# A factorization machine on gathered embeddings: the order of work around the start of its second layer

## The chip, the cores and the metric

The kernel runs on all 8 cores of one Trainium2 chip, each with its own eighth of the batch; the cores don't talk to each other. The metric is the device time of the slowest core in microseconds (us). Of the kernel before there are three timed executions, median 122.92 us (122.72 to 122.99), and one profiled execution of 123.13 us.

## The reference

39 tables give each of 512 samples 39 embeddings of 16 numbers. A compressed interaction network of two layers works on them, then a small dense network.

```python
def _cin_layer(x0, xk, W, b):
    out = jnp.einsum('bhd,bmd,shm->bsd', xk, x0, W) + b[None, :, None]
    return jax.nn.relu(out)

e = jnp.stack([tbl_0[ids[:, 0]], ..., tbl_38[ids[:, 38]]], axis=1)   # (512, 39, 16)
x1 = _cin_layer(e, e, W1, b1)       # W1 (128, 39, 39)
x2 = _cin_layer(e, x1, W2, b2)      # W2 (128, 128, 39)
z = jnp.concatenate([x1.sum(-1), x2.sum(-1)], axis=-1)
h = jnp.concatenate([z, dense_ctx], axis=1)          # 272
h = jnp.maximum(h @ W_top1 + b_top1, 0.0)            # 512
h = jnp.maximum(h @ W_top2 + b_top2, 0.0)            # 256
y = h @ W_top3
```

## The kernel before, in words

**Tiling.** A core has 64 samples. They are worked in three parts of 16, 16 and 32 samples (`E`), called part 0, 1 and 2 here. With the 16 numbers of an embedding a part has 256, 256 or 512 columns, that is 2, 2 and 4 tiles of 128 columns; two tiles are a pair, so part 0 is pair 0, part 1 is pair 1, and part 2 is pairs 2 and 3.

**Gather and turn.** GpSimd issues 20 indirect DMAs, 5 for each of the first two parts and 10 for the last (L322, in portions `GATHERS`). VectorE spreads the gathered rows with a mask (`set_apart`, L380, the masked copy, two halves of a part), and TensorE turns them with 32 small matmul records of 16 or 32 columns (`turn`, L582). ScalarE casts the result to its high part and VectorE subtracts it for the low part (`x_high_part`, `x_low_part`), both rows of `x_split`.

**Layer 1** of a part: TensorE repeats rows of `x_split` with a selection (`repeat`, L597); repeat 0 becomes the first factor (ScalarE, `first_factor`), repeats 1 to 7 are multiplied with it by VectorE (`product`, L398), and each product goes through a matmul with W1 (`layer1`, L607). Then VectorE adds the bias b1 and takes the relu (`finish_x1`, L404, which waits for `small_in`, the loads of b1 and b2), ScalarE casts `x1_high`, VectorE subtracts `x1_low` (L409). `scalars` and `copy_scalars` put x0 into the shape in which layer 2 uses it.

**Layer 2** goes over pairs, over 10 groups g of 4 fields, and over the 2 tiles (halves) of a pair: 80 banks, named (pair, g, half). A bank is three matmuls of 512 columns (384 in the last group): high by high, high by low, low by high (L647, L648, L651). W2 is split likewise: ScalarE casts `w2_high` piece by piece, VectorE subtracts `w2_low` (`w2_low_piece`, L371), one piece for each group; group g of pair 0 waits for piece g. Each of the four fields of a bank is then scaled by x0 and summed, either by VectorE out of PSUM (`add_bank`, L430 and L428), or by ScalarE (`scale_bank`, L543), whose results GpSimd sums (L344). The last two pieces of work of a pair are a fold of GpSimd's sums and `finish_x2` on VectorE.

**Order.** All five engines' instructions are written by hand. Layer 1 of parts 1 and 2 is strung between the banks: `layer1_behind(at)` is called behind each pair of banks, at = 10 x pair + g, and tables (`TURN_AT`, `FIRST_AT`, `SECOND_AT`, `X1_AT`) say what comes where. So for part 1, the product j stands behind group j + 1 and its matmul behind group j + 2. `EARLY = 3` pieces of the low part of W2 stand in layer 1 of part 0, behind the products in `W2_LOW_AT`; the seven others stand behind groups 0 to 6 of pair 0. Part 1 is turned before the first bank of layer 2; its masked copy stands before x1 of part 0 on VectorE. SP issues loads in order: ids, selection, fold, W1, then (once the gathers of part 0 are in) the ten pieces of W2, then b1 and b2, then (once the gathers of the last part are in) the weights of the dense network.

**The end.** The dense network has 4 matmuls of p2 by two halves (L724), a relu on VectorE for each half (L499), 8 matmuls in 16 records for the second layer (L732), which wait for both relus, two relus (L503), and the last layer (L737).

Of the kernel before, what the change touches and what calls it, by code (L numbers as in the profile page):

```python
# [85 lines left out]
OPENS = [next(b for b in ACT_ORDER if b[0] == pair and b[2] == half) for pair in range(PAIRS) for half in range(2)]  # L86
POOL_ORDER = [bank for bank in ACT_ORDER if bank not in OPENS]
SCALED_RING = 6  
APART1_AT = 6  
EARLY = 3  # L90
LOADS_EARLY = 0
W2_LOW_AT = (3, 4, 5)

H1, H2 = 512, 256
O1, O2 = H1 // P, H2 // P
# [3 lines left out]

GATHERS = (5, 0, 5)
TURN_AT = (None, -1, 8)
FIRST_AT = (None, 0, 10)
SECOND_AT = (None, 1, 11)
LAG = (None, 1, 1)
X1_AT = tuple(at if at is None else at + L1_TILES - 1 + lag for at, lag in zip(SECOND_AT, LAG))
# [8 lines left out]
def build(nc, args, out):  # L115
# [4 lines left out]
    with ExitStack() as ctx:  # L120
# [168 lines left out]
        @block.sync  # L289
        def _(sp):  # L290
            sp.dma_start(ids_sb[:], ids.rearrange("p (k n) -> p k n", k=2)).then_inc(ids_in, 16)
            sp.dma_start(select_raw[:], select).then_inc(select_in, 16)
            sp.dma_start(fold_sb[:], fold).then_inc(fold_in, 16)
            sp.dma_start(w1_fwd_sb[:], w1_fwd).then_inc(w1_in, 16)
            sp.dma_start(w1_bwd_sb[:], w1_bwd).then_inc(w1_in, 16)
            for n in range(GROUPS):
                if n == LOADS_EARLY:
                    sp.wait_ge(gathered[0], 16 * FH[0])
                sp.dma_start(w2_raw[:, pieces(n)], w2[:, pieces(n)]).then_inc(w2_in[n], 16)
            sp.dma_start(b1_sb[:], b1).then_inc(small_in, 16)  # L300
            sp.dma_start(b2_rep[:], bass.AP(b2.tensor, 0, [[0, P], [1, S]])).then_inc(small_in, 16)
            sp.wait_ge(gathered[LAST], 16 * FH[LAST])
            sp.dma_start(dense_sb[:], dense_t).then_inc(mlp_in, 16)
            sp.dma_start(wt1_z_sb[:], wt1_z.rearrange("(k p) n -> p k n", p=P)).then_inc(mlp_in, 16)
            sp.dma_start(wt1_d_sb[:], wt1_d).then_inc(mlp_in, 16)
            sp.dma_start(wt2_sb[:], wt2.rearrange("(k p) n -> p k n", p=P)).then_inc(mlp_in, 16)
            sp.dma_start(bt2_sb[:], bass.AP(bt2.tensor, 0, [[1, P], [P, O2]]), allow_slow_non_contiguous=True).then_inc(mlp_in, 16)
            sp.dma_start(wt3_sb[:], bass.AP(wt3.tensor, 0, [[1, P], [P, O2]]), allow_slow_non_contiguous=True).then_inc(mlp_in, 16)

            sp.wait_ge(y_ready, 1)  # L310
            sp.dma_start(out.rearrange("b o -> o b"), y_sb[:]).then_inc(y_out, 16)
            sp.wait_ge(y_out, 16)

        @block.gpsimd
        def _(pool):
# [13 lines left out]
            pool.wait_ge(x_turned, 1)  # L329
            for n in range(ROWS[1], ROWS[2]):  # L330
                gather(1, n)
            pool.wait_ge(x1_ready, 1)
            for n in range(ROWS[LAST], ROWS[LAST] + GATHERS[0]):
                gather(LAST, n)

# [24 lines left out]
        def _(dve):  # L360
# [110 lines left out]
            for j in range(L1_TILES):  # L471
                product(0, j)
                if j in W2_LOW_AT:
                    w2_low_piece(W2_LOW_AT.index(j))
                if j == APART1_AT:
                    set_apart(1)
            finish_x1(0)
            x1_low_part(0)
            x_low_part(1)
            for pair, g, half in L2_ORDER:  # L480
                if (pair, g, half) == DVE_ORDER[0] or g == 0 and half == 0:
                    dve.wait_ge(x0_ready, CHUNK_OF[pair] + 1)
                if (pair, g, half) in DVE_ORDER:
                    add_bank((pair, g, half))
                if half == 0:
                    continue
                if pair == 0 and g == GROUPS - EARLY:
                    pool_x1(0)
                if pair == 0 and g < GROUPS - EARLY:
                    w2_low_piece(EARLY + g)  # L490
                if pair > 0 and g == 2:
                    finish_x2(pair - 1)
                layer1_behind(pair * GROUPS + g)
# [15 lines left out]
        def _(act):  # L509
# [47 lines left out]
            nc.scalar.copy(act_first[:], zero[:])  # L557
            x_high_part(0)
            first_factor(0)
            for n in range(GROUPS):  # L560
                w2_high_piece(n)
            copy_scalars(0)
            x1_high_part(0)
            x_high_part(1)
            for pair, g, half in L2_ORDER:
                if g == 0 and half == 0:
                    act.wait_ge(x0_ready, CHUNK_OF[pair] + 1)
                if (pair, g, half) in ACT_ORDER:
                    scale_bank((pair, g, half))
                if half == 1:  # L570
                    layer1_behind(pair * GROUPS + g)

        @block.tensor
        def _(pe):
# [128 lines left out]
            for j in range(L1_TILES):  # L703
# [2 lines left out]
                    repeat(0, j + len(rep_bank))  # L706
                if j == L1_TILES - 2:
                    scalars(0)
                if j == L1_TILES - 1:
                    turn(1)  # L710
            for n, (pair, g, half) in enumerate(L2_ORDER):
                layer2(n)
                if half == 0:
                    continue
                if pair > 0 and g == 6:
# [10 lines left out]
                last.then_inc(h1_made, 1)  # L726
            for bank in (2, 3, 7):
                wait_read(last_in(bank))
            pe.wait_ge(h1_ready, 2)
            for o in range(O2):  # L730
                for k in range(O1):
                    last = nc.tensor.matmul(h2_bank[o], wt2_sb[:, k, o * P:(o + 1) * P], h1[:, k, :],  # L732
                                            start=(k == 0), stop=(k == O1 - 1))
                last.then_inc(h2_made, 1)
            for o in range(O2):
                pe.wait_ge(h2_ready, o + 1)
                last = nc.tensor.matmul(y_bank, wt3_sb[:, o:o + 1], h2[:, o, :], start=(o == 0), stop=(o == O2 - 1))  # L737
# [82 lines left out]
```

## Time and profile before

| | us |
|---|---|
| median of 3 timed runs | 122.92 |
| profiled execution, its own time | 123.13 |
| span of core 6, the slowest, in it | 121.3 |
| spans of the other cores | 118.4 to 120.6 |
| TensorE (PE) busy on core 6 | 98.4 (81%) |
| VectorE (DVE) busy | 81.3 (67%) |
| GpSimd (POOL) busy | 69.9 (58%) |
| ScalarE (ACT) busy | 57.2 (47%) |

The profile is of one execution; what lies around its span is 1.8 us. PE is TensorE's matmul row, PEld its weight loads, SPq the queue of SP. Names in rows leave out digits, so `x_low<-x,x_high` at L409 is x1's low part, `w_low` is `w2_low`, and `x<-banks,b_sb` is x1. Times in a row are the start and the duration in us; matmuls overlap, so the distance from start to start says how fast they go.

### The profile page before, as it was taken

The page shows a single profiled execution, that of the slowest core. Times are in us where ns is not written, and L with a number is a line of the kernel's source. Part 1 is how long each engine was busy: PE and PEld are TensorE (multiplying, and loading weights), DVE is VectorE, ACT ScalarE, POOL GpSimd, SP SyncE. Part 2 cuts the span into 40 slices and gives each one's busy share as a digit, 9 for nine tenths or more (in the row PEclk, how much of TensorE's full clock was granted, in tenths as well). Part 3 has the DMA queues.
Part 4 walks back from the last instruction along what each step waited for, and adds up shares of the span by engine and source line. Part 5 has one row for each costly group of instructions (what it writes and reads, how often), then busy time and mean ns, then how long its engine had stood idle before and what let it go on. Part 6 is the DMA issues. An engine that isn't in the chain of part 4 may idle for free.

```text
span 121.3 us, 1627 instructions; the slowest of 8 cores (118.4 to 121.3 us)
## 1 busy us (share of the span) xinstructions
PE 98.4 (81%) x470; PEld 77.0 (63%) x470; DVE 81.3 (67%) x220; ACT 57.2 (47%) x189; POOL 69.9 (58%) x65
## 2 busy tenths in 40 slices
PE   0000769879978996999999999779999999995793
PEld 0000758678855764798567676468888888885691
DVE  3024147455299999988897455599989799896201
ACT  4000066811833544346953745837776877730000
POOL 1771077037316779848393784892998979880000
PEclk9999999975699999999999999999999999998555
DMA  3680699501000010650000000000000000000000
GB/s 31 157 233 20 205 210 305 158 0 8 5 5 3 3 8 3 191 171 0 0 5 0 0 0 3 0 0 0 8 0 0 3 0 0 0 0 0 0 5 0
DMA packets 4424, 5.28 MB, mean 44 GB/s; under 512 B 1564, under 2 KB 2652, under 8 KB 4415
## 3 DMA queue, kind: packets, MB, share of 16 engines
q1 hardware_dynamic: 3775, 5.01, 15.2%
q0 software_dynamic: 640, 0.17, 1.5%
q8 instruction: 4, 0.07, 0.2%
q14 instruction: 5, 0.04, 0.1%
HBM read 5.17 MB, written 0.00 MB: 43 GB/s over the span
## 4 chain that ended last, share of the span: by engine, by line
PE 60%; DVE 17%; DMA 10%; issue 6%; POOL 3%; SPq 1%; ACT 1%; DVEq 0%
PE banks L647 13%; PE banks L651 12%; PE banks L648 12%; PE banks L607 8%; DMA w_bwd_sb<-in_w_bwd 7%; PE banks L582 5%; DVE acc L430 5%; DMA emb<-in_tables,rows_sb 3%; POOL emb L322 3%; PE banks L732 3%; DVE emb_apart L380 3%; DVE prod L398 2%; PE banks L597 2%; PE banks L660 2%; PE banks L724 2%
## 5 line engine op out<-in xcount | busy, mean ns | idle before, releaser
L344 POOL TENSOR_TENSOR part<-part,scaled 128x512 f32<-128x512 f32 (+1 forms) x34 | 43.9, 1292 | 20.3 <-ACT scaled L543 17.4
L543 ACT ACTIVATE scaled<-banks,x 128x128 f32<-128x128 f32 x133 | 37.2, 375 | 22.9 <-PE banks L651 22.1
L430 DVE SCALAR_TENSOR_TENSOR acc<-banks,x,acc 128x128 f32<-128x128 f32 x131 | 36.1, 339 | 2.4 <-PE banks L651 2.4
L647 PE MATMUL banks<-w_high,x_high 128*128 128x512 f32 (+1 forms) x80 | 33.3, 416 | 0.5 <-ACT x_high L530 0.5
L651 PE MATMUL banks<-w_high,x_low 128*128 128x512 f32 (+1 forms) x80 | 31.9, 399 | 0.8 <-DVE x_low L409 0.8
L648 PE MATMUL banks<-w_low,x_high 128*128 128x512 f32 (+1 forms) x80 | 31.9, 399 | 0.0
L322 POOL DMA_INDIRECT emb<-in_tables,rows_sb x20 | 19.4, 971 | 15.8 <-PE banks L582 5.6
L607 PE MATMUL banks<-prod,w_sb 117*128 117x256 f32 (+1 forms) x42 | 18.4, 527 | 3.1 <-DVE prod L398 3.1
L647 PEld LDWEIGHTS banks<-w_high,x_high 128*128 128x128 f32 x80 | 15.6, 195 | 5.3 <-issue 1.2
L582 PE MATMUL banks<-fold_sb,emb_apart 128*40 128x16 f32 (+1 forms) x96 | 7.4, 230 | 13.7 <-DVE emb_apart L380 13.6
L651 PEld LDWEIGHTS banks<-w_high,x_low 128*128 128x128 f32 x80 | 15.5, 194 | 4.6 <-DVE x_low L409 1.2
L648 PEld LDWEIGHTS banks<-w_low,x_high 128*128 128x128 f32 x80 | 15.6, 195 | 3.0 <-issue 0.2
L582 PEld LDWEIGHTS banks<-fold_sb,emb_apart 128*40 128x40 f32 x96 | 7.0, 162 | 14.6 <-issue 12.8
L398 DVE TENSOR_TENSOR prod<-first,banks 117x256 f32<-117x256 f32 (+1 forms) x21 | 10.4, 504 | 6.1 <-PE banks L597 3.9
L597 PE MATMUL banks<-x_split,select_sb 104*117 104x256 f32 (+1 forms) x24 | 13.4, 582 | 1.1 <-DVE x_split L388 1.1
L607 PEld LDWEIGHTS banks<-prod,w_sb 117*128 117x128 f32 x42 | 8.0, 222 | 7.4 <-DVE prod L398 3.9
L543 ACT ACTIVATE part<-banks,x 128x128 f32<-128x128 f32 x32 | 9.0, 383 | 6.4 <-PE banks L651 6.4
L371 DVE TENSOR_TENSOR w_low<-w_raw,w_high 128x512 fp32r<-128x512 f32 (+1 forms) x10 | 9.2, 920 | 0.0
L518 ACT CAST x_split<-banks 40x256 fp32r<-40x256 f32 (+1 forms) x3 | 1.3, 436 | 14.1 <-PE banks L582 14.1
L597 PEld LDWEIGHTS banks<-x_split,select_sb 104*117 104x117 f32 x24 | 5.2, 230 | 3.4 <-issue 2.6
L513 ACT CAST w_high<-w_raw 128x512 fp32r<-128x512 f32 (+1 forms) x10 | 5.8, 608 | 1.5 <-DMA w_raw<-in_w 1.4
L430 DVE SCALAR_TENSOR_TENSOR acc<-banks,x,b_rep 128x128 f32<-128x128 f32 x8 | 2.8, 344 | 4.6 <-PE banks L651 4.6
(45 smaller groups left out, 65.2 us busy)
## 6 DMA issues: line engine op xcount, KB each, us to landing
w_raw<-in_w SPq DMA_DIRECT2D x9, 256.0 KB, 6.3
wt_z_sb<-in_wt_z SPq DMA_DIRECT2D x1, 512.0 KB
wt_sb<-in_wt SPq DMA_DIRECT2D x1, 512.0 KB
w_fwd_sb<-in_w_fwd SPq DMA_DIRECT2D x1, 409.5 KB
w_bwd_sb<-in_w_bwd SPq DMA_DIRECT2D x1, 409.5 KB
select_raw<-in_select SPq DMA_DIRECT2D x1, 396.5 KB
emb<-in_tables,rows_sb POOLq DMA_INDIRECT x20, 2.9
w_raw<-in_w SPq DMA_DIRECT2D x1, 192.0 KB, 7.2
```

Of the source, the lines that this page charges most:

```text
L322: nc.gpsimd.indirect_dma_start(out=emb[:, n, :], out_offset=None, in_=tables, in_offset=bass.IndirectOffsetOnAxis(ap=rows_sb[:, n:n + 1], ...
L344: nc.gpsimd.tensor_tensor(part[:, t, 0:width], part[:, t, 0:width], scaled[:, (n - 1) % SCALED_RING, 0:width], ALU.add).then_inc(part_adde ...
L371: nc.vector.tensor_tensor(w2_low[:, pieces(n)], w2_raw[:, pieces(n)], w2_high[:, pieces(n)].bitcast(F32), ALU.subtract).then_inc(w2_low_re ...
L398: nc.vector.tensor_tensor(prod[:, n % PROD_RING, 0:WIDTH[c]], first[:, COLS[c]], factor, ALU.mult).then_inc(prod_ready, 1)
L430: nc.vector.scalar_tensor_tensor(acc[:, odd, t, :], src, scalar, b2_rep[:] if opens and k == 0 else acc[:, odd, t, :], ALU.mult, ALU.add). ...
L543: last = nc.scalar.mul(dst[:, k * S:(k + 1) * S], l2_dst(bank)[:, k * S:(k + 1) * S], x0[:, t, m:m + 1])
L582: last = nc.tensor.matmul(turned(c)[:, d * E[c]:(d + 1) * E[c]], emb_apart[:, c, :, d], fold_sb[:, FOLD[E[c]]], start=True, stop=True)
L597: nc.tensor.matmul(rep_bank_of(c, i), select_sb[:, i * L1_ROWS:(i + 1) * L1_ROWS], x_split[:, COLS[c]], start=True, stop=True).then_inc(re ...
L607: nc.tensor.matmul(x1_bank[:, 0:WIDTH[c]], w1_sb[:, j, :], prod[:, n % PROD_RING, 0:WIDTH[c]], start=(j == 0), stop=(j == L1_TILES - 1)).t ...
L647: nc.tensor.matmul(dst, x1_high[:, tile], w2_high[:, cols], start=True, stop=False)
L648: nc.tensor.matmul(dst, x1_high[:, tile], w2_low[:, cols], start=False, stop=False)
L651: nc.tensor.matmul(dst, x1_low[:, tile], w2_high[:, cols], start=False, stop=True).then_inc(l2_made, 1)
```

## The change

Seven edits. The order of instructions changes on every engine but GpSimd, where one wait changes.

- Part 1 is turned behind bank (0, 0, 0) of layer 2, no longer ahead of it (`TURN1_BEHIND`); its first factor and scalars stand behind bank (0, 0, 1) (`FIRST1_BEHIND`).
- On VectorE, x1 and x1's low part of part 0 stand ahead of the masked copy of part 1.
- GpSimd's first portion of gathers of the last part waits for the turning of part 1 (`x_turned` 2), no longer for x1.
- b1 and b2 are loaded ahead of W2.
- Five low pieces of W2 stand in layer 1 of part 0 (behind products 2 to 6), two behind bank (0, 0, 0), three behind groups 1 to 3. The reduction of x1 of part 0 (`pool_x1`) moves with them from group 7 to group 5.
- ScalarE casts seven high pieces, then x0's scalars and x1's high part, then three high pieces (`HIGHS_FIRST`).
- The second dense layer goes over the first half of h1 for both outputs, which waits for the first relu alone, then over the second half.

```diff
-APART1_AT = 6  
-EARLY = 3
+EARLY = 5
-W2_LOW_AT = (3, 4, 5)
+W2_LOW_AT = (2, 3, 4, 5, 6)
+HIGHS_FIRST = 7
-TURN_AT = (None, -1, 8)
-FIRST_AT = (None, 0, 10)
+TURN_AT = (None, None, 8)
+FIRST_AT = (None, None, 10)
+TURN1_BEHIND = (0, 0, 0)
+FIRST1_BEHIND = (0, 0, 1)
@@ SP
             sp.dma_start(w1_bwd_sb[:], w1_bwd).then_inc(w1_in, 16)
+            sp.dma_start(b1_sb[:], b1).then_inc(small_in, 16)
+            sp.dma_start(b2_rep[:], bass.AP(b2.tensor, 0, [[0, P], [1, S]])).then_inc(small_in, 16)
             for n in range(GROUPS):
...
-            sp.dma_start(b1_sb[:], b1).then_inc(small_in, 16)
-            sp.dma_start(b2_rep[:], bass.AP(b2.tensor, 0, [[0, P], [1, S]])).then_inc(small_in, 16)
@@ GpSimd
-            pool.wait_ge(x1_ready, 1)
+            pool.wait_ge(x_turned, 2)
@@ VectorE
-                if j == APART1_AT:
-                    set_apart(1)
             finish_x1(0)
             x1_low_part(0)
-            x_low_part(1)
+            set_apart(1)
...
+                if (pair, g, half) == TURN1_BEHIND:
+                    w2_low_piece(EARLY)
+                    w2_low_piece(EARLY + 1)
+                if (pair, g, half) == FIRST1_BEHIND:
+                    x_low_part(1)
...
-                if pair == 0 and g < GROUPS - EARLY:
-                    w2_low_piece(EARLY + g)
+                if pair == 0 and 1 <= g < GROUPS - EARLY - 1:
+                    w2_low_piece(EARLY + 1 + g)
@@ ScalarE
-            for n in range(GROUPS):
+            for n in range(HIGHS_FIRST):
                 w2_high_piece(n)
             copy_scalars(0)
             x1_high_part(0)
+            for n in range(HIGHS_FIRST, GROUPS):
+                w2_high_piece(n)
@@ TensorE
-                if j == L1_TILES - 1:
-                    turn(1)
             for n, (pair, g, half) in enumerate(L2_ORDER):
                 layer2(n)
+                if (pair, g, half) == TURN1_BEHIND:
+                    turn(1)
+                if (pair, g, half) == FIRST1_BEHIND:
+                    repeat(1, 0)
+                    scalars(1)
...
-            pe.wait_ge(h1_ready, 2)
-            for o in range(O2):
-                for k in range(O1):
-                    last = nc.tensor.matmul(h2_bank[o], wt2_sb[:, k, o * P:(o + 1) * P], h1[:, k, :],
-                                            start=(k == 0), stop=(k == O1 - 1))
-                last.then_inc(h2_made, 1)
+            for k_half in range(2):
+                pe.wait_ge(h1_ready, k_half + 1)
+                for o in range(O2):
+                    for k in range(k_half * O1 // 2, (k_half + 1) * O1 // 2):
+                        last = nc.tensor.matmul(h2_bank[o], wt2_sb[:, k, o * P:(o + 1) * P], h1[:, k, :],
+                                                start=(k == 0), stop=(k == O1 - 1))
+                    if k_half == 1:
+                        last.then_inc(h2_made, 1)
```

TensorE from the last layer-1 matmul of part 0 to the second bank of layer 2, before (L582 is the turn of part 1, L647 to L651 a bank, L597 and L617 part 1's first repeat and scalars):

```order
L607 MATMUL banks<-prod,w1_sb 128x256
L582 MATMUL banks<-fold_sb,emb_apart 40x16 x16
L647 MATMUL banks<-w2_high,x1_high 128x512
L648 MATMUL banks<-w2_low,x1_high 128x512
L651 MATMUL banks<-w2_high,x1_low 128x512
L647 MATMUL banks<-w2_high,x1_high 128x512
L648 MATMUL banks<-w2_low,x1_high 128x512
L651 MATMUL banks<-w2_high,x1_low 128x512
L597 MATMUL banks<-x_split,select_sb 117x256
L617 MATMUL banks<-select_sb,x_split 128x40 x2
```

The same place after, where the lines stand 10 further down:

```order
L617 MATMUL banks<-prod,w1_sb 128x256
L657 MATMUL banks<-w2_high,x1_high 128x512
L658 MATMUL banks<-w2_low,x1_high 128x512
L661 MATMUL banks<-w2_high,x1_low 128x512
L592 MATMUL banks<-fold_sb,emb_apart 40x16 x16
L657 MATMUL banks<-w2_high,x1_high 128x512
L658 MATMUL banks<-w2_low,x1_high 128x512
L661 MATMUL banks<-w2_high,x1_low 128x512
L607 MATMUL banks<-x_split,select_sb 117x256
L627 MATMUL banks<-select_sb,x_split 128x40 x2
```

One bank has moved ahead of the turn; the rest keeps its place.

VectorE from the last product of part 0 to the second bank that it sums, before (L398 product, L380 masked copy, L404 x1, L409 x1's low part, L388 x's low part, L430 and L428 a bank, L371 a low piece):

```order
L398 TENSOR_TENSOR prod<-first,banks 117x256
L380 TENSOR_TENSOR emb_apart<-emb,fold_sb 128x40x8 x2
L404 TENSOR_SCALAR x1<-banks,b1_sb 128x256
L409 TENSOR_TENSOR x1_low<-x1,x1_high 128x256
L388 TENSOR_TENSOR x_split<-banks,x_split 40x256
L430 SCALAR_TENSOR_TENSOR acc<-banks,x0,b2_rep 128x128
L428 TENSOR_SCALAR acc<-banks,x0 128x128
L430 SCALAR_TENSOR_TENSOR acc<-banks,x0,acc 128x128 x2
L371 TENSOR_TENSOR w2_low<-w2_raw,w2_high 128x512
L430 SCALAR_TENSOR_TENSOR acc<-banks,x0,b2_rep 128x128
```

And after, with lines 2 further down:

```order
L400 TENSOR_TENSOR prod<-first,banks 117x256
L373 TENSOR_TENSOR w2_low<-w2_raw,w2_high 128x512
L406 TENSOR_SCALAR x1<-banks,b1_sb 128x256
L411 TENSOR_TENSOR x1_low<-x1,x1_high 128x256
L382 TENSOR_TENSOR emb_apart<-emb,fold_sb 128x40x8 x2
L432 SCALAR_TENSOR_TENSOR acc<-banks,x0,b2_rep 128x128
L430 TENSOR_SCALAR acc<-banks,x0 128x128
L432 SCALAR_TENSOR_TENSOR acc<-banks,x0,acc 128x128 x2
L373 TENSOR_TENSOR w2_low<-w2_raw,w2_high 128x512 x2
L390 TENSOR_TENSOR x_split<-banks,x_split 40x256
L432 SCALAR_TENSOR_TENSOR acc<-banks,x0,b2_rep 128x128
```

x1 and its low part have moved ahead of the masked copy, x's low part behind bank (0, 0, 0) and two low pieces. A third place on VectorE is groups 4 and 5 of pair 0, before:

```order
L430 SCALAR_TENSOR_TENSOR acc<-banks,x0,acc 128x128 x4
L371 TENSOR_TENSOR w2_low<-w2_raw,w2_high 128x512
L398 TENSOR_TENSOR prod<-first,banks 117x256
L430 SCALAR_TENSOR_TENSOR acc<-banks,x0,acc 128x128 x4
L371 TENSOR_TENSOR w2_low<-w2_raw,w2_high 128x512
L398 TENSOR_TENSOR prod<-first,banks 117x256
```

And after, the same two groups, without pieces and with the reduction:

```order
L432 SCALAR_TENSOR_TENSOR acc<-banks,x0,acc 128x128 x4
L400 TENSOR_TENSOR prod<-first,banks 117x256
L432 SCALAR_TENSOR_TENSOR acc<-banks,x0,acc 128x128 x4
L417 TENSOR_REDUCE p1<-x1 128x16
L400 TENSOR_TENSOR prod<-first,banks 117x256
```

## Rows read from the trace of the kernel before

**Rows 1.** Stretches of core 6: window, length, each engine's busy us, clock, DMA share, GB/s

```profile
0.00:12.00 12.00, 0.00 (x0) 0.00 (x0) 2.90 (x5) 1.47 (x2) 5.40 (x10) 1.00 0.50 111
...
25.00:26.00 1.00, 1.00 (x16) 1.00 (x17) 0.62 (x2) 0.34 (x1) 0.10 (x1) 0.85 0.00 0
...
32.00:33.00 1.00, 1.00 (x5) 0.81 (x4) 0.00 (x0) 0.88 (x4) 0.00 (x0) 0.73 0.11 8
...
40.00:50.00 10.00, 8.85 (x39) 6.46 (x38) 9.67 (x26) 4.58 (x16) 8.48 (x8) 1.00 0.10 6
50.00:76.00 26.00, 25.60 (x126) 18.55 (x124) 18.98 (x47) 15.63 (x56) 16.18 (x14) 1.00 0.13 42
```

**Rows 2.** The same view, core 0 (engines in order: PE, PEld, DVE, ACT, POOL)

```profile
29.00:30.00 1.00, 1.00 (x6) 0.89 (x5) 1.00 (x3) 0.44 (x2) 0.90 (x1) 0.61 0.07 8
```

**Rows 3.** Order of time, core 6, opening of layer 2; brackets: idle before, what ended it

```profile
23.08 0.68 PE L607 MATMUL banks<-prod,w_sb 117*128 117x256 f32 x2
...
24.34 0.89 DVE L380 TENSOR_TENSOR emb_apart<-emb,fold_sb 128x320 f32<-128x320 f32 x2 [1.75 <-DMA emb<-in_tables,rows_sb]
...
24.88 2.42 PE L582 MATMUL banks<-fold_sb,emb_apart 128*40 128x16 f32 x32 [1.12 <-DVE emb_apart L380]
25.15 0.48 DVE L404 TENSOR_SCALAR x<-banks,b_sb 128x256 f32<-128x256 f32 x1
...
26.10 0.42 DVE L409 TENSOR_TENSOR x_low<-x,x_high 128x256 fp32r<-128x256 f32 x1 [0.47 <-ACT x_high L530]
```

**Rows 4.** The load of b2, core 6: its issue in order of time, its landing

```profile
17.87 0.74 SPq L301 DMA_DIRECT2D b_rep<-in_b  x1
...
b_rep<-in_b SPq DMA_DIRECT2D x1, 64.0 KB, 6.2
```

**Rows 5.** The chain that ended last, core 6: start, us, what

```profile
27.30 0.72 PE banks L647
28.03 0.43 PE banks L648
...
80.22 0.23 PE banks L648
```

**Rows 6.** Low pieces of W2 (min/median/max ns), and they with GpSimd's sums in time

```profile
L371 DVE TENSOR_TENSOR w_low<-w_raw,w_high x10: 677/684/1918, 19.3 to 45.5; 128x512 fp32r<-128x512 f32 x9, 128x384 fp32r<-128x384 f32 x1
...
35.82 1.28 POOL L344 TENSOR_TENSOR part<-part,scaled 128x512 f32<-128x512 f32 x1 [3.99 <-ACT scaled L543]
...
36.09 1.56 DVE L371 TENSOR_TENSOR w_low<-w_raw,w_high 128x512 fp32r<-128x512 f32 x1
...
45.72 7.25 POOL L344 TENSOR_TENSOR part<-part,scaled 128x512 f32<-128x512 f32 x5
```

**Rows 7.** Order of time, core 6: layer-1 matmuls of part 1

```profile
40.26 0.70 PE L607 MATMUL banks<-prod,w_sb 117*128 117x256 f32 x2
...
42.30 0.63 PE L607 MATMUL banks<-prod,w_sb 117*128 117x256 f32 x2
...
49.89 0.60 PE L607 MATMUL banks<-prod,w_sb 117*128 117x256 f32 x2
```

**Rows 8.** Order of time, core 6: SP behind the last gathers, and their masked copy

```profile
46.99 0.25 SPq L303 DMA_DIRECT2D dense_sb<-in_dense_t  x1
...
49.58 2.26 DVE L380 TENSOR_TENSOR emb_apart<-emb,fold_sb 128x320 f32<-128x320 f32 x2
```

**Rows 9.** Low parts of x1, core 6: ns min/median/max, first and last start

```profile
L409 DVE TENSOR_TENSOR x_low<-x,x_high x3: 425/427/1468, 26.1 to 78.0; 128x256 fp32r<-128x256 f32 x2, 128x512 fp32r<-128x512 f32 x1
```

**Rows 10.** Order of time, core 6: the second dense layer

```profile
112.74 1.97 PE L724 MATMUL banks<-p,wt_z_sb 128*128 128x64 f32 x8 [0.32 <-DVE p L496]
113.90 0.29 DVE L499 TENSOR_SCALAR h<-banks 128x128 f32<-128x128 f32 x1 [1.21 <-PE banks L724]
114.75 0.29 DVE L499 TENSOR_SCALAR h<-banks 128x128 f32<-128x128 f32 x1 [0.56 <-PE banks L724]
...
115.19 3.65 PE L732 MATMUL banks<-h,wt_sb 128*128 128x64 f32 x16 [0.47 <-DVE h L499]
```

More of the change, by code:

```diff
@@ L569, in _ @@
                     scale_bank((pair, g, half))
+                if (pair, g, half) == FIRST1_BEHIND:
+                    first_factor(1)
+                    copy_scalars(1)
                 if half == 1:
@@ L708, in _ @@
                     scalars(0)
-                if j == L1_TILES - 1:
-                    turn(1)
             for n, (pair, g, half) in enumerate(L2_ORDER):
                 layer2(n)
+                if (pair, g, half) == TURN1_BEHIND:
+                    turn(1)
+                if (pair, g, half) == FIRST1_BEHIND:
+                    repeat(1, 0)
+                    scalars(1)
                 if half == 0:
```

## The prediction, made before the result was known

> **What bounds the kernel now.** I read the table of stretches first (core 6, the slowest, then core 0 beside it), then the order of time in the stretches that the change touches. The stretches show three regimes on core 6 [rows 1]. From 50 to 76 TensorE is busy 25.60 of 26 us: what arrives there earlier ends earlier. From 40 to 50 VectorE is busy 9.67 of 10 and TensorE only 8.85: here VectorE sets the pace. 
>
> **Front: first bank ahead of turning, x1 ahead of the masked copy, biases early.** Now the last layer-1 product of part 0 ends at 23.08 + 0.68 = 23.76, but VectorE stands in the queue at the masked copy (L380) until its gathers land: 24.34. Only then come x1 (25.15), x1's low part (26.10), and TensorE, which turned from 24.88 for 2.42 us, opens layer 2 at 27.30 [rows 3, 5]. Beside that, x1 could not have come at 23.8 in any order: it also waits for b2, issued at 17.9 behind the ten pieces of W2 and landed 6.2 us later, at 24.1 [rows 4]. The move of the two small loads ahead of W2 takes that away. SP has nothing else to do there while it waits for the first gathers. The 64 KB of b2 now stand beside these gathers: at the 111 GB/s that the first 12 us moved [rows 1] they are 0.6 us if the gathers waited for all of them, and nothing if the other loads still end later than the gathers. They stand last in SP's queue, behind W1, which VectorE needs for the same masked copy, so I take 0.
>
> After: x1 at 23.80; its low part 0.95 later, as now (25.15 to 26.10), at 24.75, and TensorE starts the bank there too. Three matmuls 0.23 apart at the full clock against 0.43 at half [rows 5]; the third waits for the low part (0.42, until 25.17) and ends near 25.5. The masked copy runs from 25.17 (gathers long there) for 0.89, its first half frees the turn at about 25.65, which lasts until 25.65 + 2.42 = 28.07. The second bank starts then, 0.77 later than layer 2 starts now, with one bank less to do. If the clock rises at the moment it rises now, that bank was worth 3 x 0.43 = 1.28, gain 0.51. If it rises a fixed time after the dense work restarts, the bank was worth 3 x 0.23 = 0.70, loss 0.07. I take a gain of 0.25.
>
> The first factor of part 1 and its scalars stay where they are on TensorE (behind bank (0,0,1)). Their operand, the low part of x, now queues on VectorE behind the bank's four sums (26.1 to 27.2) and two low pieces (0.68 each, to 28.5), and itself needs the turn and ScalarE's cast behind it (VectorE waits 0.47 for such a cast now, row 26.10): 28.55, done at 29.0, before TensorE has finished the bank at 28.07 + 1.28 = 29.35. No cost. ScalarE's last three pieces of W2 come behind x1's high part, in the time of the turn, when nothing else wants ScalarE. GpSimd's five gathers now start on x1 (25.15 + 0.48) and after on the turn (28.07), 2.4 later. GpSimd then stood idle for 3.99 before its first sum at 35.82 [rows 6], which comes 0.25 earlier, so 1.3 of cover is left; without it each late microsecond would go to the later gathers.
>
> **Middle: the low parts of W2.** Ten subtractions, 0.68 us each when nothing is in the way, 1.92 at worst [rows 6]. Now three stand in layer 1 of part 0 and seven in layer 2 at groups 0 to 6. After, five stand in layer 1: the new one behind product 2 fits in VectorE's pause there (it waits for TensorE's next repeat), the one behind product 6 in the pause of 1.75 us before the gathers. Two stand behind bank (0,0,0), at 27.2 to 28.5, where VectorE now waits for TensorE. Three are left at groups 1 to 3, none at 4 to 6; the reduction of x1 moves from group 7 to 5.
>
> What this is worth is read from the layer-1 matmuls of part 1, one for each group: they start at 40.26, 42.30 and so on to 49.89, four rounds in 9.63 us [rows 7]. A round that VectorE does not hold takes 2.04 (40.26 to 42.30): six matmuls of a pair of banks, one of layer 1, one repeat. Four of those are 8.16, gain 1.47; that round held a piece on VectorE and still kept TensorE's pace, so without one, or with the reduction in its place, VectorE does not bound. Most of the gain is one piece: the last one, at 45.53, took 1.92. The rows say why: a subtraction at 36.09 took 1.56, to 37.65, while GpSimd's sum ran from 35.82 to 37.10, so it ended 0.55 behind it; from 45.72 five sums ran back to back for 7.25 us [rows 6]. The Trainium skill (SBUF — State Buffer, on the port pair that VectorE and GpSimd share) has it as an exclusive lock: an instruction of VectorE with two inputs in SBUF, against one of GpSimd that reads SBUF, waits until the other is done. The rows agree. Upper bound of this term: 1.6 (rounds of 2.0, if TensorE waits a little even in the one I take). Lower bound: 0.3, if the wait for GpSimd, 1.92 - 0.68 = 1.24, lands on another instruction of VectorE (1.47 - 1.24 = 0.23). I take 1.5. For groups 1 to 3 I take nothing: their pieces meet GpSimd as before.
>
> What is late next: the gathers of the last part. SP sees them landed at 46.99, and the masked copy that needs them starts at 49.58 [rows 8]. Both move. The gathers hang on GpSimd's second sum, which follows TensorE, so they come some 0.3 earlier, 46.7; the copy comes 0.25 + 1.5 earlier less what lies behind it in the last round, at about 47.2. It fits by half a microsecond, no more.
>
> And there is one collision to pay. GpSimd's five sums now last until 52.97, and x1's low part of part 1 runs after them. After, GpSimd is only about 0.5 earlier (52.4) but VectorE 1.75: that low part falls at some 51.5 into the last sum. Three such low parts took 0.425, 0.427 and, twice as wide and beside a busy GpSimd, 1.47 [rows 9]. So 0 to 1.04, and as TensorE has the last group of part 0 before it, I take 0.25 lost.
>
> **Tail: top layer by halves.** Now the 16 records of the second dense layer start at 115.19, behind VectorE's second relu (114.75 + 0.30), and are issued every 0.22 (3.65 less the drain of the last, over 16). The eight records before them start at 112.74 [rows 10]. By halves, the first eight need only the first relu, which is done at 114.2, so they follow at once: at 112.74 + 8 x 0.22 = 114.5 to 114.73. The second relu is long done when the second eight come (116.3). The last step keeps its order. Gain 0.46 to 0.67; I take 0.6.
>
> **Sum.** 0.25 + 1.5 - 0.25 + 0.6 = 2.1. Against the profiled execution's own 123.13 that is 121.0; this execution is 0.21 above the median of the runs, 122.92, so the forecast is **120.8 us**. Between the middle and the tail nothing is touched, and TensorE's share there lets the gain through.
>
> **Rivals.**
> 1. The gain of the middle is turned into a new wait: the gathers of the last part land after VectorE is ready for them, or the low part of x1 waits a whole sum. For: margins of 0.5 and 1.3 only, and GpSimd starts its gathers 2.4 later. Against: they have 1.3 us of cover. Then front and tail stay with 0.5 of the middle: 0.25 + 0.6 + 0.5 = 1.35, less up to 0.8 more for the collision: 121.6 to 122.4, so 122.0. Chance 0.17.
> 2. The clock is better than now. The quiet stretch of TensorE now runs from 23.76 to 27.30, broken only by the turn's matmuls of 16 columns; after, three full matmuls stand in it. If they keep the level up or bring it back sooner, up to half of the 4.4 us from 28.07 to 32.5 comes on top; VectorE then bounds, so I count 1.2: 119.6. For: core 0 shows that the low stretch can end 2.7 us sooner. Against: the restart is later. Chance 0.1. The Trainium skill (TensorE: Matmul & The Clock Gate, on what happens at the gate) says that the throttled state is the default and activity releases it; no row here shows what three matmuls count.
> 3. Slower: the clock is worse. The dense work restarts at 28.07 behind a longer broken stretch, and the level stays at 1.2 GHz into the rounds after 32.5. Each microsecond of TensorE's work there costs half; to eat 2.1 + 0.25 takes 4.7 us of it, so from a rise later than about 38 the kernel is slower. With a rise at 41, 124. Against: no core shows a rise later than 32.5. Chance 0.05.
> 4. The change does not do what it says: x1 still waits, the first bank comes no sooner, TensorE and not VectorE held the rounds. Only the tail is left: 122.3. Chance 0.06.
>
> **How the numbers follow.** Forecast 0.62, the rivals as given. The sum of the lower bounds is -0.07 + 0.3 - 1.04 + 0.46 = -0.35, of the upper ones 0.51 + 1.6 + 0.67 = 2.8. From these and the rivals, the range is 119.4 to 122.2. A measurement of this kernel can tell 0.2% (0.25 us) from no change. Faster: forecast, rival 2, most of 1 and 4: 0.90. Slower: rival 3 and a little of the lower bounds: 0.06. Same: 0.04.
>
> **What would show it.** Right: on the slowest core layer 2's first matmul at 24.8, then the turn, then a bank near 28; rounds of about 2.0 between layer-1 matmuls of part 1 from group 4 on; the second dense layer within 0.1 behind the one before. Wrong: VectorE or TensorE idle before the third masked copy, a low part of x1 over 1 us with a stall of TensorE behind it, a granted clock of 0.5 beyond 33, or a piece of W2 that holds a product in layer 1 of part 0.

## The result

The changed kernel took 121.43 us (median of 13 runs, 120.22 to 122.53), the kernel before, run beside it, 123.28 (13 runs). The ratio is 0.9835, 95% interval 0.981 to 0.986: 1.65%, 2.0 us faster. That ratio, like those below, leaves out slow executions, those more than 1.5% above the fastest of their kernel or with one half of the chip's cores behind the other (four of the changed kernel's 13); the medians of all 13 are 1.85 apart. The forecast was a gain of 2.1.

In the profiled execution the slowest core, now core 1, has a span of 118.8 us against 121.3. The page of the changed kernel (sections 1 and 2, and a group of section 5, whose columns are busy us, mean ns of one, idle before):

```profile
PE 97.5 (82%) x470; PEld 76.6 (64%) x470; DVE 79.8 (67%) x220; ACT 57.1 (48%) x189; POOL 70.1 (59%) x65
...
PEclk9999999999589999999999999999999999997555
...
L373 DVE TENSOR_TENSOR w_low<-w_raw,w_high 128x512 fp32r<-128x512 f32 (+1 forms) x10 | 7.3, 735 | 0.0
```

The ten low pieces of W2 fell from 9.2 us of VectorE to 7.3, and the dip of the clock, a stretch at 0.5 at the opening of layer 2, is shorter on core 1 than it was on core 6: two slices (5 and 8) where three stood (7, 5 and 6). The opening on core 1, which answers to [rows 3, 5] (order of time: start, us, instruction, idle before and what ended it):

```profile
23.61 0.68 PE L617 MATMUL banks<-prod,w_sb 117*128 117x256 f32 x2
...
24.40 0.48 DVE L406 TENSOR_SCALAR x<-banks,b_sb 128x256 f32<-128x256 f32 x1 [1.16 <-PE banks L617]
...
25.35 0.42 DVE L411 TENSOR_TENSOR x_low<-x,x_high 128x256 fp32r<-128x256 f32 x1 [0.47 <-ACT x_high L535]
25.37 0.50 PE L657 MATMUL banks<-w_high,x_high 128*128 128x512 f32 x1 [1.08 <-ACT x_high L535]
...
26.26 2.41 PE L592 MATMUL banks<-fold_sb,emb_apart 128*40 128x16 f32 x32
...
28.61 0.50 PE L657 MATMUL banks<-w_high,x_high 128*128 128x512 f32 x1
```

From the last layer-1 matmul of part 0 it is 1.76 us to the first bank (forecast 1.67) and 5.00 to the second (forecast 4.99). The rounds of part 1 and what stands at their end, which answer to [rows 7, 8]:

```profile
39.95 0.70 PE L617 MATMUL banks<-prod,w_sb 117*128 117x256 f32 x2 [0.71 <-DVE prod L400]
...
47.18 0.24 SPq L305 DMA_DIRECT2D dense_sb<-in_dense_t  x1
...
47.87 1.97 DVE L382 TENSOR_TENSOR emb_apart<-emb,fold_sb 128x320 f32<-128x320 f32 x2
...
48.24 0.60 PE L617 MATMUL banks<-prod,w_sb 117*128 117x256 f32 x2
...
51.74 0.95 DVE L411 TENSOR_TENSOR x_low<-x,x_high 128x256 fp32r<-128x256 f32 x1 [0.47 <-ACT x_high L535]
```

Four rounds take 8.29 us, not 9.63. The gathers land 0.7 us ahead of the masked copy that needs them (forecast 0.5). x1's low part of part 1 did run into a sum of GpSimd: 0.95 in place of 0.43. The tail, which answers to [rows 10]:

```profile
110.85 1.97 PE L737 MATMUL banks<-p,wt_z_sb 128*128 128x64 f32 x8 [0.32 <-DVE p L501]
...
112.62 3.62 PE L746 MATMUL banks<-h,wt_sb 128*128 128x64 f32 x16
112.86 0.29 DVE L504 TENSOR_SCALAR h<-banks 128x128 f32<-128x128 f32 x1 [0.56 <-PE banks L737]
```

The 16 records start 1.77 behind the eight before them, where it was 2.45: 0.68 gained, and they start before the second relu.

**A ledger over all cores.** One core says little here, since the clock differs from core to core. So I cut the span of each of the 8 cores at the same instructions and took means, from the starts of rows like those above. "Product 6" is the start on VectorE of the last product of layer 1 of part 0, "(1, j)" the layer-1 matmul of part 1 with product j; the tail runs from the first matmul of the last two layers (L724, after L737) to the copy of y. "Low" is how long the granted clock stood at 0.5 at the opening of layer 2.

| mean over 8 cores, us | before | after | gain |
|---|---|---|---|
| start of the first masked copy of part 0 | 11.14 | 11.46 | -0.32 |
| from there to product 6 | 10.27 | 10.28 | 0 |
| product 6 to (1, 2) | 17.97 | 17.44 | 0.53 |
| (1, 2) to (1, 6) | 9.56 | 8.28 | 1.28 |
| (1, 6) to the first matmul of layer 1 of part 2 | 9.93 | 9.79 | 0.14 |
| from there to the tail | 52.72 | 52.73 | 0 |
| tail | 6.76 | 6.01 | 0.75 |
| low clock at the opening: mean; cores over 6 us | 4.27; 2 of 8 | 3.41; 0 of 8 | |

The sum is 2.4 us on a mean core. It is a comparison of one execution of each kernel.

### The profile page after: what moved, and what is told of

It reads as the page before. It is cut to its first block, busy times and chain, and to the rows that moved or that the text cites. A ratio compares the mean times of both kernels' runs of the same rounds, so it can differ in the third digit from the quotient of the medians.

```text
span 118.8 us, 1627 instructions; the slowest of 8 cores (116.2 to 118.8 us)
## 1 busy us (share of the span) xinstructions
PE 97.5 (82%) x470; PEld 76.6 (64%) x470; DVE 79.8 (67%) x220; ACT 57.1 (48%) x189; POOL 70.1 (59%) x65
## 4 chain that ended last, share of the span: by engine, by line
PE 70%; DVE 15%; DMA 4%; issue 4%; POOL 4%; ACT 1%; DVEq 0%; ACTq 0%
PE banks L657 14%; PE banks L661 13%; PE banks L658 13%; PE banks L617 13%; PE banks L592 6%; DVE acc L432 5%; PE banks L607 4%; POOL emb L324 3%; PE banks L746 3%; DMA emb<-in_tables,rows_sb 3%; DVE prod L400 2%; PE banks L670 2%; PE banks L737 2%; DMA ids_sb<-in_ids 2%; DVE w_low L373 2%
## 5 line engine op out<-in xcount | busy, mean ns | idle before, releaser
L617 PE MATMUL banks<-prod,w_sb 117*128 117x256 f32 (+1 forms) x42 | 18.6, 536 | 1.8 <-DVE prod L400 1.7
L617 PEld LDWEIGHTS banks<-prod,w_sb 117*128 117x128 f32 x42 | 8.5, 230 | 5.4 <-issue 2.1
L373 DVE TENSOR_TENSOR w_low<-w_raw,w_high 128x512 fp32r<-128x512 f32 (+1 forms) x10 | 7.3, 735 | 0.0
```

What stands on the lines that cost most here:

```text
L373: nc.vector.tensor_tensor(w2_low[:, pieces(n)], w2_raw[:, pieces(n)], w2_high[:, pieces(n)].bitcast(F32), ALU.subtract).then_inc(w2_low_re ...
L617: nc.tensor.matmul(x1_bank[:, 0:WIDTH[c]], w1_sb[:, j, :], prod[:, n % PROD_RING, 0:WIDTH[c]], start=(j == 0), stop=(j == L1_TILES - 1)).t ...
```

## The experiments

Twelve kernels, timed in five rounds each against the kernel before on their chip. Ratios are to that kernel; the changed kernel stands at 0.9835 (0.981 to 0.986).

**1. The tail alone undone.**

```diff
-            for k_half in range(2):
-                pe.wait_ge(h1_ready, k_half + 1)
...
+            pe.wait_ge(h1_ready, 2)
```

> The changed kernel with the second dense layer as before (it waits for both relus). Theory: the halves give back the wait for the second relu and no more, 0.6 to 0.7 us, so this kernel is 0.65 us slower than the changed one, ratio to the kernel before 0.989, and in the trace the 16 records start about 0.45 behind the records before them. Rival: the tail gain is partly a clock effect of other origin; then this run keeps half of it or more.

Measured: 0.9872 (0.9832 to 0.9911), so the halves are worth 0.37%, about 0.46 us, though the two intervals overlap. The mean tail was 6.48 against 6.01. Both theories hold in part: a tail wholly at the low clock took 6.88 without halves (five of eight cores before; cores 0 and 1 here) and 6.17 with them (four cores of the changed kernel), 0.71 for the edit; but in this kernel, which arrives as early as the changed one, the six other cores had the high clock in part of the tail (6.12 to 6.50). So of the 0.75 in the ledger some 0.5 is the edit and the rest the clock.

**2. The biases behind W2.**

```diff
-            sp.dma_start(b1_sb[:], b1).then_inc(small_in, 16)
-            sp.dma_start(b2_rep[:], ...).then_inc(small_in, 16)
             for n in range(GROUPS):
...
+            sp.dma_start(b1_sb[:], b1).then_inc(small_in, 16)
+            sp.dma_start(b2_rep[:], ...).then_inc(small_in, 16)
```

> The changed kernel with b1 and b2 loaded behind W2, as before. Theory A (the early loads free x1): x1 of part 0 waits for b2 until some 24.1, so x1 comes about 0.3 to 1.0 later than the last layer-1 matmul allows, and the kernel is 0.2 to 0.8 us slower than the changed one. Theory B (the early loads stand beside the first gathers and cost as much): the first masked copy of part 0 starts 0.3 us earlier than in the changed kernel (mean over the cores 11.15 against 11.46), and the two balance: within 0.2 us of the changed one.

Measured: 0.9813 (0.9787 to 0.984), not slower than the changed kernel. Theory B. The first masked copy started at 11.11 in the mean, x1 came 2.00 behind product 6 against 1.74. So early biases bring x1 0.26 nearer to the product and everything before it 0.35 later. In VectorE's rows the masked copy follows its own sum of W1 with no pause on six of the eight cores here (core 1):

```profile
9.96 1.09 DVE L369 TENSOR_TENSOR w_sb<-w_fwd_sb,w_bwd_sb 117x896 f32<-117x896 f32 x1 [3.56 <-DMA w_bwd_sb<-in_w_bwd]
10.97 0.89 DVE L382 TENSOR_TENSOR emb_apart<-emb,fold_sb 128x320 f32<-128x320 f32 x2
```

and in the changed kernel it waits on seven of eight, for its gathers; on core 5 the same sum stands at the same moment:

```profile
9.96 1.09 DVE L369 TENSOR_TENSOR w_sb<-w_fwd_sb,w_bwd_sb 117x896 f32<-117x896 f32 x1 [3.07 <-DMA w_bwd_sb<-in_w_bwd]
...
11.35 0.89 DVE L382 TENSOR_TENSOR emb_apart<-emb,fold_sb 128x320 f32<-128x320 f32 x2 [0.30 <-DMA emb<-in_tables,rows_sb]
```

Across the kernels that ran together the difference repeats: 11.11 late against 11.45, 11.69 and 11.57 early; 11.35 late against 11.80, 11.60 and 11.76 early; 11.43 and 11.40 in the middle of W2 against 11.84 and 11.85 early. That is 0.25 to 0.6 us, some 0.4, in the means over 8 cores of one execution of each kernel.

**3. The low pieces where they were.**

```diff
-EARLY = 5
+EARLY = 3
-W2_LOW_AT = (2, 3, 4, 5, 6)
+W2_LOW_AT = (3, 4, 5)
...
-                if (pair, g, half) == TURN1_BEHIND:
-                    w2_low_piece(EARLY)
-                    w2_low_piece(EARLY + 1)
...
-                if pair == 0 and 1 <= g < GROUPS - EARLY - 1:
-                    w2_low_piece(EARLY + 1 + g)
+                if pair == 0 and g < GROUPS - EARLY:
+                    w2_low_piece(EARLY + g)
```

> The changed kernel with the low parts of W2 where they were (three in layer 1 of part 0, seven behind groups 0 to 6, reduction of x1 at group 7). Theory: the middle of the gain is the pieces of groups 4 to 6; four rounds of the layer-1 matmuls of part 1 take 9.6 us again instead of 8.3, and the kernel is 1.3 us slower than the changed one, ratio to before about 0.994. Rival (VectorE has slack elsewhere, TensorE absorbs it): at most 0.5 us slower.

Measured: 0.9935 (0.9907 to 0.9962), 1.0% or 1.2 us slower than the changed kernel, and the interval lies clear of its. The four rounds took 9.56, to the hundredth what they took before. The last piece is back with its cost (slowest core):

```profile
46.22 1.92 DVE L373 TENSOR_TENSOR w_low<-w_raw,w_high 128x384 fp32r<-128x384 f32 x1
```

This kernel also says what the rest of the change is worth in time: 0.65%, 0.8 us. Less the 0.46 of number 1 that leaves some 0.3 for the front and the early biases together, and no run undoes the front alone.

**4. The turn ahead of the first bank on TensorE, x1 first on VectorE.**

```diff
+            turn(1)
             for n, (pair, g, half) in enumerate(L2_ORDER):
                 layer2(n)
-                if (pair, g, half) == TURN1_BEHIND:
-                    turn(1)
```

> The changed kernel with the turn of part 1 ahead of the first bank on TensorE, as before; on VectorE x1 stays ahead of the masked copy. Theory: the turn then starts only when the masked copy behind x1 is through, near 25.7, the first bank near 28, one bank (0.7 at the full clock, 1.3 at half) later than in the changed kernel, 0.7 to 1.3 us slower than it. Rival on the clock: three full matmuls ahead of the turn keep the granted clock up for longer; then here it falls 2 us or so earlier against the last layer-1 matmul, the low stretch covers more of layer 2's banks, and more cores show a low stretch of 6.8 instead of 3.4 us: 1.3 to 2 us slower.

Measured: 1.0105 (1.0063 to 1.0147), slower than the kernel before, and 2.7% or 3.3 us slower than the changed one: more than either theory gave. (1, 2) came 3.25 later behind product 6. Two things add. The low clock lasted 7.7 in the mean, 10.2 us on four cores and 6.8 on two. And TensorE waited for the low part of x, which VectorE now reached only behind bank (0, 0, 0) and two low pieces (profiled execution, core 6):

```profile
24.50 2.41 PE L592 MATMUL banks<-fold_sb,emb_apart 128*40 128x16 f32 x32 [1.95 <-DVE emb_apart L382]
...
30.35 0.42 DVE L390 TENSOR_TENSOR x_split<-banks,x_split 40x256 fp32r<-40x256 f32 x1
30.86 0.53 PE L607 MATMUL banks<-x_split,select_sb 104*117 104x256 f32 x1 [1.71 <-issue]
```

So this run shows that x1 first on VectorE is a loss without the bank first on TensorE. Its time does not part the clock from the wait, but its cores do in part. On the two with a low stretch of 3.4, as in the changed kernel, (1, 0) came 14.3 and 14.4 behind product 6, where the changed kernel has 12.1 to 12.9: that is the loss without a longer dip. On the four with 10.2 it came at 16.4 to 17.0, another 2 to 2.6 later. The longer low stretch that the rival on the clock named did come, on six cores; why it came is not shown.

**5. The low pieces alone, on the kernel before.**

```diff
-EARLY = 3
+EARLY = 5
-W2_LOW_AT = (3, 4, 5)
+W2_LOW_AT = (2, 3, 4, 5, 6)
...
+                if pair == 0 and g == 0:
+                    w2_low_piece(EARLY)
+                    w2_low_piece(EARLY + 1)
...
```

> The kernel before with one part of the change alone: five low pieces of W2 in layer 1 of part 0, two behind bank (0,0,0), three behind groups 1 to 3, the reduction at group 5. Theory: the middle term stands by itself, so the four rounds take 8.3 us instead of 9.6 and the kernel is 1.2 us faster than before, ratio 0.990. Rival: the term needs the early front; then the gathers of the last part or a sum of GpSimd takes it back, under 0.6 us.

In this kernel the two pieces come behind the second bank of group 0, (0, 0, 1), and not behind the first.

Measured: 0.9918 (0.9882 to 0.9955), 1.0 us faster. The four rounds took 8.25. The term stands by itself; this is number 3 from the other side.

**6. Four unneeded matmuls in TensorE's pause.**

```diff
+            keep_warm(4)
             for n, (pair, g, half) in enumerate(L2_ORDER):
```

> The changed kernel with four matmuls of 128 columns that compute nothing needed, into a free bank, ahead of the first bank of layer 2, in TensorE's pause of 1.08 us there. Theory (what TensorE does ahead of the turn decides when the clock falls): the low stretch begins later or stays at 3.4 us on more cores, no core has 6.8, and the kernel is 0.2 to 0.6 us faster than the changed one. Rival: the start of the low stretch is random against the work, no change, or 0.1 us slower where the four matmuls end behind x1's high part.

Measured: 0.9808 (0.9774 to 0.9842). All 8 cores had a low stretch of 3.41, as in the changed kernel's profiled execution. For the other executions there is only each core's mean clock. A core with 6.8 us low at the opening and a tail at the low clock has 0.925 to 0.93. Counting the cores under 0.931 is rough, since the tail counts too: number 10 has a core with 6.8 low and a mean of 0.945. In the 6 runs here no core was under 0.931, of the changed kernel's 11%, of the kernel before's, beside this one, 43%. The stretch began no later. The ratio is 0.3% better than the changed kernel's, but the intervals overlap, so it stays likely only; numbers 10 and 11 test it better.

**7. The turn in two halves around bank (0, 0, 1); 8. two banks ahead of the turn.** Both with the first factor behind bank (0, 1, 0).

```diff
-FIRST1_BEHIND = (0, 0, 1)
+FIRST1_BEHIND = (0, 1, 0)
...
-                    turn(1)
+                    turn(1, range(D // 2))
+                if (pair, g, half) == (0, 0, 1):
+                    turn(1, range(D // 2, D))
```

```diff
-TURN1_BEHIND = (0, 0, 0)
+TURN1_BEHIND = (0, 0, 1)
```

> The changed kernel with the turn of part 1 in two halves, the first behind bank (0,0,0), the second behind bank (0,0,1), and the first factor of part 1 behind bank (0,1,0). Theory on the clock: the stretch of small matmuls is broken by three full ones, so the clock stays up on more cores: mean low stretch well under 3.4 us, 0.5 to 1 us faster than the changed kernel. Rival: each half waits or the clock falls as before, and the later first factor pushes the first product of part 1; equal to 0.5 us slower.

> The changed kernel with two banks ahead of the turn of part 1 instead of one, and the first factor behind bank (0,1,0). Theory: the turn is no longer covered by anything but comes in a place where its masked copy is surely ready; 0.7 us more work at the full clock before it, the low stretch begins later; VectorE's first product of part 1 comes 0.7 us later and GpSimd's gathers too: within 0.3 us of the changed kernel. Rival: the gathers of the last part land after VectorE is ready for the third masked copy, 0.5 to 1 us slower.

Measured: 7 at 0.9932 (0.9895 to 0.9969), 8 at 0.9855 (0.9816 to 0.9893). Splitting failed: the low clock lasted 7.3 in the mean. In both kernels TensorE stood still for 1.05 behind the turn, on all 8 cores, until VectorE had worked off x's low part (number 8, core 0):

```profile
29.60 0.47 PE L657 MATMUL banks<-w_high,x_high 128*128 128x512 f32 x1 [1.05 <-DVE x_split L390]
```

In the changed kernel, and with it in numbers 1 to 3, the second bank stands there and no core has this wait. Two banks are level with one in time, but what the clock did is new: on four cores it never fell at the opening, on the four others it fell for 6.8 us. Two cores of that execution, the same stretch (columns as in [rows 1]), first one where it did not fall, then one where it did:

```profile
28.00:32.00 4.00, 2.51 (x17) 1.83 (x16) 0.82 (x3) 2.83 (x11) 2.57 (x3) 1.00 0.05 4
...
28.00:32.00 4.00, 2.95 (x13) 2.47 (x13) 0.42 (x1) 2.33 (x9) 2.77 (x3) 0.55 0.04 4
```

Number 12 shows the same. On the four cores without a dip (1, 0) came at 33.5 to 33.9, on the others at 35.1 to 36.4: the dip is worth about 2 us to a core. But the slowest core sets the time, and every core pays the 1.05.

**9. GpSimd's gathers released by x1, as before.**

```diff
-            pool.wait_ge(x_turned, 2)
+            pool.wait_ge(x1_ready, 1)
```

> The changed kernel with GpSimd's first portion of gathers of the last part released by x1 of part 0, as before, and not by the turn of part 1. Theory: the wait costs nothing, since GpSimd stands idle after these gathers; within 0.3 us of the changed kernel. Rival: earlier gathers bring the third masked copy forward or leave GpSimd's sums earlier, 0.3 to 0.6 us faster; or they stand beside the gathers of part 1, slower.

Measured: 0.984 (0.9803 to 0.9878). No difference: what the later release costs or buys is less than this measurement sees.

**10. The biases behind the third piece of W2; 11. that with the four matmuls; 12. two banks with the four matmuls.**

```diff
                 if n == LOADS_EARLY:
                     sp.wait_ge(gathered[0], 16 * FH[0])
+                if n == 3:
+                    sp.dma_start(b1_sb[:], b1).then_inc(small_in, 16)
+                    sp.dma_start(b2_rep[:], ...).then_inc(small_in, 16)
```

> The changed kernel with b1 and b2 loaded behind the third piece of W2. Theory: ahead of W2 they stand beside the first gathers and cost 0.3 to 0.4 us there (first masked copy at 11.5 with them, 11.1 without, means over the cores of six runs), at the end of W2 they hold x1 by 0.26; in the middle neither, so the first copy is at 11.1 and x1 1.7 behind the last product: 0.3 us faster than the changed kernel. Rival: the difference in the first copy is chance; no change.

> The changed kernel with the biases behind the third piece of W2 and the four unneeded matmuls ahead of layer 2 together. Theory: both small gains add, 0.5 to 0.7 us faster than the changed kernel, ratio about 0.979. Rival: the four matmuls only move the start of the low stretch, ratio as with the biases alone.

> Two banks ahead of the turn and the four unneeded matmuls ahead of them. With two banks four cores of the profiled execution had no low stretch, four had 6.8 us. Theory (more full matmuls ahead of the turn keep the clock up): with the four matmuls more cores have none, and the kernel is 0.5 us or more faster than with two banks alone, ratio 0.980. Rival: the turn alone brings the clock down on half of the cores whatever stands ahead, the slowest core decides, and the ratio stays at 0.985.

Measured: 10 at 0.9863 (0.9823 to 0.9903), 11 at 0.9779 (0.9752 to 0.9807), 12 at 0.9885 (0.9848 to 0.9922). Number 10 missed: the first copy did come early (11.43, beside 11.84 for number 9), and yet the kernel is no faster. Its theory, that in the middle the biases cost neither, is refuted by its rows: on four of its cores the loads of W2 behind the biases came late, a cast of ScalarE waited for one, and VectorE's fifth low piece, behind product 6, waited 0.3 to 1.1 for its cast. So did four cores of number 11, and none of any other kernel here. On core 0 TensorE then stood still for 3.04, where the changed kernel has 1.08:

```profile
21.79 0.62 ACT L519 CAST w_high<-w_raw 128x512 fp32r<-128x512 f32 x1 [3.62 <-DMA w_raw<-in_w]
...
25.36 0.50 PE L658 MATMUL banks<-w_high,x_high 128*128 128x512 f32 x1 [3.04 <-ACT x_high L536]
```

Three of these four cores had a low stretch of 6.8 or 10.2 us, and 27% of the cores over its runs had a clock under 0.931. Number 11, the same with the pause filled, had one core with 6.8, 7% of cores under 0.931, and has the best ratio of the study: 2.2%, 2.7 us faster than the kernel before. Against number 10, beside which it ran, it is 0.84% faster with intervals that do not meet, so here the four matmuls did pay; against numbers 2 and 6 its interval overlaps. Number 12: again four cores with no dip and two with 6.8 us, the wait of 1.05 on all eight, and no gain in time.

## Why the prediction was right, and where it was not

- **Front, forecast 0.25 within -0.07 to 0.51.** The stretch behind product 6 gained 0.53, just over the bound. The first bank came where the working put it. The step that missed is the clock: I moved only its rise, and it was the fall that moved, 2.1 us later behind product 6 (7.0 against 4.9 in the mean), so on core 1 both of the first banks and the turn ran at the full clock and the dip lay from 30.1 to 33.6. That is rival 2 in a small measure. It also brought one of my signs of being wrong, a clock of 0.5 beyond 33, on core 1 and core 3: there it was a later dip of 3.4 us, not a longer one, so the sign was badly chosen. In time the front is not shown by itself.
- **Biases, forecast 0.** This step failed. I had taken that W1 lands last whatever the biases do, from core 6, where the copy followed the sum of W1 at once. On three cores of the same execution it already waited, 0.2 to 0.3 us. The runs put 0.4 us on the early biases: the gathers then land behind that sum. Its reason for x1, the wait for b2, was real but worth 0.26. My upper bound of 0.6 held, the value taken did not.
- **Middle, forecast 1.5.** The right mechanism, a little too large: 1.28 in the ledger, 1.0 to 1.2 in the two experiments on time. The rounds were priced at 2.04; they took 2.07 in the mean over rounds and cores, since the second of the four took 2.21. As the working said, most of it was one round, the one with the long piece: 3.14 before, 2.07 after.
- **Collision, forecast -0.25.** The lock came (0.95 where 0.43 was the bare price), but the loss did not: that stretch gained 0.14. On the profiled cores TensorE lost 0.1 beside the low part (a matmul of 0.48 where others take 0.39), and the turn of part 2 ran 2.43 where it had 2.69; that the turn waited less for the second half of its copy is my reading.
- **Tail, forecast 0.6.** Right: 0.46 by time, 0.71 at like clock, and 0.68 on core 1.
- **Gathers.** The margin forecast at 0.5 was 0.7, GpSimd stood idle for 1.27 before its first sum on core 1 (forecast 1.3), and number 9 shows no cost of the later release.
- **Sum.** 2.1 forecast; 2.4 on a mean core, 2.0 in time. The time goes by the slowest core, and which core that is hangs on the clock. In the kernel before, it had a mean clock under 0.931 in 30 of the 46 executions counted beside the experiments, in the changed kernel in four of nine: the four parts do not reach it alike. The total is closer to the forecast than its terms are: the missed 0.3 to 0.4 of the biases and the short middle were made up by the front and the clock's share of the tail. That much of the hit is luck.

## What to carry to other kernels

Where an elementwise engine paces a stretch, look at which of its instructions have no deadline there, and move them into its own earlier pauses: that was half of the gain, and the part that a profile prices best. Small loads put "for nothing" ahead of an idle queue are not free if the transfers beside them end within a few tenths of the next consumer. And where all cores do the same work, read every core's clock before explaining the slowest: four matmuls in a pause of 1 us took 0.8% off one kernel here (numbers 10 and 11) and an unproven 0.3% off another.

## What the runs showed of the hardware

- The dip of the clock at the opening lasted 3.41, 6.83 or 10.24 us on every core that had one, 104 of the 112 of the 14 profiles, also when nothing but the order of a few instructions differed. The eight without one are half of the cores of the two kernels with two banks ahead of the turn. The Trainium skill (TensorE: Matmul & The Clock Gate, on the gate) has the throttled state as the default and activity as what releases it; the kernels with more full matmuls ahead of the turn agree, in the share of cores and not in each core.
- In the six kernels with one bank ahead of a whole turn and no unneeded matmuls (the changed one and numbers 1, 2, 3, 9, 10) the length of the dip goes with when the first bank came. On the 38 cores where it came up to 3.20 behind product 6 the dip was 3.41, on the ten where it came at 3.28 or later 6.83 or 10.24. With four matmuls in the pause four cores had it at 3.38 to 4.05, and a dip of 3.41. What is cause and what effect is open: the moment at which the clock had risen before differs between cores too, and may move both.
- A granted clock of 1.00 early in these profiles is not full speed. On core 6 of the changed kernel two layer-1 records of part 0 took 1.05 from 19.20, and four took 1.03 from 21.02; the clock is given as 1.00 for both.
- What a dip costs a core: in number 8, between cores with none and cores with 6.8 us of it, about 2 us at (1, 0). In number 4, between cores with 3.4 and cores with 10.2, 2 to 2.6 us.
- Every one of VectorE's subtractions out of SBUF that took long had met a sum of GpSimd. On every core of every kernel the low pieces that met none took 0.67 to 0.72, the low parts of x1 0.42 to 0.43. Of those that met one, the last piece took 1.92 before and in number 3, and a low part 0.95 in the changed kernel.
